# Strassen-Winograd in a conditional-LoRA kernel: one 512-wide product of two pairs is made by seven products of half the size

## What was changed

Product 3 of an even pair and of the following odd pair have the same right factor, B21. From pair 2 on, the two are stacked to a 2 x 2 block product of half the size, and seven products of 128 x 256 by 256 x 256 make them (six matmuls of 256 columns each). These 42 matmuls run in the even pair, where the 24 of 512 columns of both pairs are dropped. Half results are added in the banks c_ps and d_ps, with copies and three additions by ScalarE and VectorE; what belongs to the odd pair waits in SBUF (p2_b) and is added when m1 is taken. New left sums (y_sums, on GpSimd), six left parts of 256 columns, and four right factors made once come with it. The products 4 and 5 now put their left parts in the buffers of 0 and 1 (HOME), so those parts are made in the same pair, after products 0 and 1. The second pair's raw x has a buffer of its own. In the first two pairs the first products run their passes on the high part of the weight first, product 3 is put before the adapter product, B's scratch is saved before the next x is loaded, and 15 warming matmuls stand in place of 13.

```diff
+    QUARTER = HALF // 2
+    PLACE = (0, 1, 2, None, 3, 4, 5)
+    MADE = (1, 2, 0, None, 4, 5, 3)
+    HOME = (0, 1, 2, 3, 0, 1, 6)
+    OWN = tuple(range(NPROD))
+    A12_, S1_, S2_, S4_, S3_, A22_ = range(1, 7)
...
+        out_a = sb("out_a", [P, 2, HALF], F32)
+        t_parts = sb("t_parts", [P, 2, 2, 2, QUARTER], F32R)
+        out_b = sb("out_b", [P, 2, HALF], F32)
+        n_parts = sb("n_parts", [P, 2, 2, QUARTER], F32R)
+        x_raw1 = sb("x_raw1", [P, 2, K * C], F32)
+        y_sum = sb("y_sum", [P, 4, QUARTER], F32)
+        p2_b = sb("p2_b", [P, HALF], F32)
+        y_a22 = sb("y_a22", [P, 2, QUARTER], F32R)
...
+        def quarter(r, c):
+            return B21.rearrange("p (k o) -> p k o", k=KH)[:, 2 * r:2 * r + 2, c * QUARTER:(c + 1) * QUARTER]
+        B11_, B12_, B21_, B22_ = quarter(0, 0), quarter(0, 1), quarter(1, 0), quarter(1, 1)
+        T1_, T3_, T2_, N4_ = B11_, B12_, B22_, B21_
+        t1_parts = w_parts[3][:, :, 0:2, QUARTER:2 * QUARTER]
+        SMALL_RIGHT = ((T1_, t1_parts), (T3_, t_parts[:, 0, :, :, :]), (T2_, t_parts[:, 1, :, :, :]),
+                       (N4_, n_parts[:, :, :, :]))
+        def y_parts(n):
+            if n == A12_:
+                return x_hi[3][:, :], x_lo[3][:, :]
+            if n == A22_:
+                return y_a22[:, 0, :], y_a22[:, 1, :]
+            home, cols = {S1_: (4, 0), S2_: (4, 1), S3_: (5, 0), S4_: (5, 1)}[n]
+            cols = slice(cols * QUARTER, (cols + 1) * QUARTER)
+            return x_hi[home][:, cols], x_lo[home][:, cols]
+        def y_raw(n):
+            if n == A12_:
+                return x_raw[1][:, 0, HALF:2 * HALF]
+            if n == A22_:
+                return x_raw[0][:, 0, HALF + QUARTER:2 * HALF]
+            return y_sum[:, {S1_: 0, S2_: 1, S3_: 2, S4_: 3}[n], :]
...
+            load_w(B21[:, 0:1024], KH, 2, 0, b21_loaded[0])
+            load_w(B21[:, 1024:2048], KH + 2, 2, 0, b21_loaded[1])
             sp.dma_start(b_raw, b_t).then_inc(b_loaded, 16)
             sp.dma_start(scal[:, :], scalings).then_inc(scal_loaded, 16)
-            load_w(B21[:, 0:1024], KH, 2, 0, b21_loaded[0])
-            load_w(B21[:, 1024:2048], KH + 2, 2, 0, b21_loaded[1])
             sp.wait_ge(idx_loaded, 32)
             conds, adapters = picks(0)
             load_a(adapters, 0)
             load_w(B22, KH, KH, HALF, b22_loaded)
             load_w(B12, 0, KH, HALF, b12_loaded)
             load_wc(conds)
-
-            sp.wait_ge(x0_lo_ready, 4)
-            sp.wait_ge(xa_done, 1)
-            load_x(1, 0)
             for c in range(3):
                 for v, ready in enumerate((b_hi_ready, b_lo_ready)):
                     sp.wait_ge(ready, c + 1)
                     sp.dma_start(b_scratch[:, :, v, c * HALF:(c + 1) * HALF].rearrange("a r o -> (a r) o"),
                                  b_parts(c)[v].bitcast(F32)).then_inc(b_saved, 16)
+            sp.wait_ge(x0_lo_ready, 4)
+            sp.wait_ge(xa_done, 1)
+            load_x(1, 0)
             sp.wait_ge(b_saved, 96)
             load_b(adapters, 0)
             load_b(adapters, 1)
...
                 if loads_x:
-                    sp.wait_ge(x_lo_ready, 7 * p)
+                    if slot == 0:
+                        sp.wait_ge(x_lo_ready, 6 * p)
+                    else:
+                        sp.wait_ge(y_lo_ready, 6 * i)
                     sp.wait_ge(xa_done, p + 1)
                     load_x(p + 2, slot)
...
+            def small_product(bank, half, part, cols, right, opens):
+                y_hi, y_lo = y_parts(part)
+                for k in range(2):
+                    t = slice(cols * QUARTER + k * C, cols * QUARTER + (k + 1) * C)
+                    for lhs, v in ((y_hi, 0), (y_hi, 1), (y_lo, 0)):
+                        mm = nc.tensor.matmul(bank[:, half * QUARTER:(half + 1) * QUARTER], lhs[:, t], right[:, v, k, :],
+                                              start=opens and k == 0 and v == 0 and lhs is y_hi,
+                                              stop=k == 1 and lhs is y_lo, skip_group_check=True)
+                mm.then_inc(small_done, 1)
...
             def first_pair():
 
                 pe.wait_ge(x0_lo_ready, 1)
                 for kk in range(2):
                     for block in range(2):
                         for k in (2 * kk, 2 * kk + 1):
                             if block == 0:
-                                pe.wait_ge(w_lo_ready, k + 1)
+                                pe.wait_ge(w_hi_ready, k + 1)
                             elif k == 0:
                                 pe.wait_ge(x0_lo_ready, 2)
-                            mm = first_product(a_ps[1 - block], block, 0, k, True)
+                            first_product(a_ps[1 - block], block, 0, k, True, ((x_hi, 0), (x_lo, 0)))
+                        for k in (2 * kk, 2 * kk + 1):
+                            if block == 0:
+                                pe.wait_ge(w_lo_ready, k + 1)
+                            mm = first_product(a_ps[1 - block], block, 0, k, False, ((x_hi, 1),))
                         if kk == 1:
                             mm.then_inc(first_done, 1)
+                pe.wait_ge(x0_lo_ready, 3)
+                for kk in range(2):
+                    pe.wait_ge(w_hi_ready, 5 + kk)
+                    for k in (2 * kk, 2 * kk + 1):
+                        first_product(c_ps, 2, 3, k, True, ((x_hi, 0), (x_lo, 0)))
+                    pe.wait_ge(w_lo_ready, 5 + kk)
+                    for k in (2 * kk, 2 * kk + 1):
+                        first_product(c_ps, 2, 3, k, False, ((x_hi, 1),))
                 for s in range(4):
                     pe.wait_ge(x0_loaded[s], 16)
                 pe.wait_ge(a_loaded, 32)
                 xa_product(0, 0, 1)
-
                 pe.wait_ge(x0_lo_ready, 4)
+                pe.wait_ge(m5_ready, 1)
                 for k in range(KH):
-                    if k % 2 == 0:
-                        pe.wait_ge(w_lo_ready, 5 + k // 2)
-                    first_product(c_ps, 2, 3, k, True)
-                    if k == 0:
-                        pe.wait_ge(m5_ready, 1)
                     first_product(a_ps[0], 3, 3, k, False)
...
+            def even_pair(p, i):
+                pe.wait_ge(z_lo_ready, 4 * p - 4)
+                product(0, p, 1, lambda: final_z12(p))
+                pe.wait_ge(xa_lo_ready, 2 * p)
+                pe.wait_ge(a_loaded, 32 * (p + 2))
+                pe.wait_ge(x_loaded[1], 16 * i)
+                xa_product(0, 1, 0)
+                pe.wait_ge(x_loaded[0], 16 * (i + 1))
+                xa_product(1, 0, 2)
 
                 pe.wait_ge(z_sum_ready, 3 * p)
-                product(1, final_z12 if second else final_z21)
+                product(1, p, 1, lambda: final_z21(p))
+                pe.wait_ge(y_lo_ready, 6 * i - 5 + A12_)
+                small_product(d_ps, 0, A12_, 0, w_parts[3][:, :, 0:2, 0:QUARTER], True)
+                pe.wait_ge(y_lo_ready, 6 * i - 5 + S1_)
+                pe.wait_ge(small_lo_ready, 1)
+                small_product(c_ps, 1, S1_, 0, t1_parts, True)
 
                 pe.wait_ge(m1_ready, p + 1)
-                product(2, final_z21 if second else None)
-
-                product(3)
+                product(2, p, 1)
+                pe.wait_ge(p2_copied, 2 * i - 1)
+                small_product(c_ps, 0, A12_, 1, w_parts[3][:, :, 2:4, 0:QUARTER], False)
+                pe.wait_ge(y_lo_ready, 6 * i - 5 + S2_)
+                pe.wait_ge(small_lo_ready, 3)
+                pe.wait_ge(p2_added, 3 * i - 2)
+                small_product(d_ps, 0, S2_, 0, t_parts[:, 1, :, :, :], False)
+                pe.wait_ge(xa_lo_ready, 2 * p + 2)
+                pe.wait_ge(u2_ready, p + 1)
+                pe.wait_ge(b_sel_loaded[1], 64 * (p + 1))
+                low_rank(a_ps[0], 1, 0)
+                product(4, p, 1)
+                pe.wait_ge(y_lo_ready, 6 * i - 5 + S4_)
+                small_product(c_ps, 1, S4_, 0, w_parts[3][:, :, 2:4, QUARTER:2 * QUARTER], False)
+                pe.wait_ge(b_sel_loaded[0], 64 * (p + 1))
+                low_rank(c_ps, 0, 0).then_inc(lr11_done, 1)
+                pe.wait_ge(y_lo_ready, 6 * i - 5 + S3_)
+                pe.wait_ge(p2_added, 3 * i - 1)
+                small_product(d_ps, 0, S3_, 0, t_parts[:, 0, :, :, :], False)
+                pe.wait_ge(m5_ready, p + 1)
+                product(5, p, 1)
+                pe.wait_ge(y_lo_ready, 6 * i - 5 + A22_)
+                pe.wait_ge(small_lo_ready, 4)
+                pe.wait_ge(p2_added, 3 * i)
+                small_product(d_ps, 0, A22_, 0, n_parts[:, :, :, :], False)
+                low_rank(b_ps, 0, 1).then_inc(lr12_done, 1)
+                pe.wait_ge(z_sum_ready, 3 * p + 2)
+                low_rank(a_ps[0], 1, 1).then_inc(lr1_done, 1)
+                product(6, p, 1, lambda: final_z11(p))
+                final_z22(p)
+
+            def odd_pair(p, i):
+                pe.wait_ge(z_lo_ready, 4 * p - 4)
```

(256 more changed lines are left out.)

226 lines of the change are left out of this document (103 added, 123 removed).

## What the kernel has to compute

```python
x = x + einsum('bct,bcd->bdt', x, cond_weights[itok_cond])   # B=128, C=D=128, T=1024, 200 conditions
H = einsum('btd,od->bto', x, W)                              # W is 1024 x 1024
xa = einsum('btd,brd->btr', x, A[idx])                       # 8 adapters, rank 16
delta = einsum('btr,bor->bto', xa, Bm[idx]) * scalings[idx]
x = x + H + delta
```

## Where the time went without the edit

| | value |
|---|---|
| median time | 1544.98 us |
| profiled execution, its own time | 1544.44 us |
| span of its trace | 1542.6 us |
| PE busy | 1530.4 us, 99% |
| PEld (weight loads) busy | 1260.0 us, 82% |
| VectorE, ScalarE, GpSimd busy | 881.7, 630.3, 466.5 us (57, 41, 30%) |
| PE on the chain that ended last | 95% of the span |
| DMA | 151 GB/s over the span |

### Profiler output for the unedited kernel

How to read it: one execution, slowest core, us unless ns; L and a number is a source line. 1 busy time by engine, 2 the same in 40 slices (tenths; PEclk the granted TensorE clock), 3 DMA queues, 4 the chain that set the end, 5 groups by cost and what they waited for, 6 DMA issues and landing times.

```text
span 1542.6 us, 29247 instructions
## 1 busy us (share of the span) xinstructions
PE 1530.4 (99%) x8487; PEld 1260.0 (82%) x8487; DVE 881.7 (57%) x1172; ACT 630.3 (41%) x1232; POOL 466.5 (30%) x459
## 2 busy tenths in 40 slices
PE   8999999999999999999999999999999999999998
PEld 6788888888888888888888888888888888888887
DVE  7964655655555546556465565555654555655554
ACT  5543434434344434344343443433443434434342
POOL 5432332322322323323233232232232322323320
PEclk9999999999999999999999999999999999999999
DMA  7554445445454454454444544444545445444442
GB/s 273 178 155 155 126 146 181 133 150 151 142 159 148 146 165 126 150 180 134 152 127 147 178 137 145 152 142 158 151 145 166 122 150 180 135 150 127 148 150 82
DMA packets 119360, 232.99 MB, mean 151 GB/s; under 512 B 17842, under 2 KB 50612, under 8 KB 119348
## 3 DMA queue, kind: packets, MB, share of 16 engines
q1 hardware_dynamic: 118772, 231.81, 48.1%
q10 hardware_dynamic: 576, 1.05, 0.2%
HBM read 164.10 MB, written 68.68 MB: 151 GB/s over the span
## 4 chain that ended last, share of the span: by engine, by line
PE 95%; DVE 1%; issue 1%; DMA 1%; SPq 1%; ACT 0%; POOL 0%; DVEq 0%; ACTq 0%; POOLq 0%
PE a_ps L305 44%; PE b_ps L305 22%; PE c_ps L305 11%; PE xa_ps L314 4%; PE out_ps L329 4%; PE out_ps L331 4%; PE out_ps L330 4%; PE a_ps L321 2%; PE c_ps L321 1%; PE b_ps L321 1%; DMA wc_raw<-cond_w_dram 1%; DVE arena L697 0%; DVE x_lo L714 0%; DVE z_parts L738 0%; ACT w_parts L494 0%
## 5 line engine op out<-in xcount | busy, mean ns | idle before, releaser
L305 PE MATMUL a_ps<-w_parts,x_hi 128*128 128x512 f32 x2016 | 620.6, 389 | 0.0
L305 PEld LDWEIGHTS a_ps<-w_parts,x_hi 128*128 128x128 f32 x2016 | 378.4, 188 | 78.7
L305 PE MATMUL a_ps<-w_parts,x_lo 128*128 128x512 f32 x1008 | 392.1, 389 | 0.0
L305 PE MATMUL b_ps<-w_parts,x_hi 128*128 128x512 f32 x1008 | 315.6, 394 | 2.6 <-issue 2.6
L714 DVE TENSOR_TENSOR x_lo<-x_sum,x_hi 128x512 fp32r<-128x512 f32 x252 | 190.2, 755 | 115.7 <-ACT x_hi L515 115.6
L305 PEld LDWEIGHTS b_ps<-w_parts,x_hi 128*128 128x128 f32 x1008 | 187.5, 188 | 46.6 <-issue 9.0
L305 PEld LDWEIGHTS a_ps<-w_parts,x_lo 128*128 128x128 f32 x1008 | 189.2, 188 | 39.3
L305 PE MATMUL b_ps<-w_parts,x_lo 128*128 128x512 f32 x504 | 196.6, 390 | 0.0
L529 ACT CAST z_parts<-m 128x512 fp32r<-128x512 f32 x128 | 79.6, 622 | 279.2 <-DVE m L731 279.2
L888 POOL TENSOR_TENSOR wc_lo<-wc_raw,wc_hi 128x256 fp32r<-128x256 f32 x64 | 48.5, 758 | 464.3 <-ACT wc_hi L564 464.3
L731 DVE TENSOR_TENSOR m<-c_ps,m 128x512 f32<-128x512 f32 x64 | 44.2, 691 | 214.4 <-PE c_ps L321 214.4
(11 more groups left out here) (83 smaller groups left out, 1879.9 us busy)
## 6 DMA issues: line engine op xcount, KB each, us to landing
b_sel<-b_scratch SPq DMA_DIRECT2D x512, 128.0 KB, 2.7
out_dram<-arena SPq DMA_DIRECT2D x256, 256.0 KB, 2.9
x_raw<-x_t_dram SPq DMA_DIRECT2D x32, 1024.0 KB, 5.8
arena<-x_t_dram SPq DMA_DIRECT2D x31, 1024.0 KB, 4.9
a_sel<-a_t_dram SPq DMA_DIRECT2D x128, 128.0 KB, 5.0
wc_raw<-cond_w_dram SPq DMA_DIRECT2D x128, 64.0 KB, 3.2
arena<-w_t_dram SPq DMA_DIRECT2D x2, 1024.0 KB, 9.3
arena<-w_t_dram ACTq DMA_DIRECT2D x4, 256.0 KB, 5.2
```

The lines of the kernel that those rows point to most:

```text
L305: mm = nc.tensor.matmul(bank[:, :], lhs[s][:, t], w_parts[s][:, v, k, :], start=OPENS[s] and k == 0 and v == 0 and lhs is x_hi, stop=k == ...
```

## A guess before measuring

The prediction took TensorE to bound the kernel where the change acts; 12.4 us saved over 31 turns and 2 us in the first two pairs, together 14.4 us less, gave 1531 us, range 1523 to 1546.

## Timing with the edit

New time over old: 1.0117, so slower.

The changed kernel takes 1563.09 us (median of four runs, 1562.87 to 1564.55) beside 1544.99 us before: 18.1 us more, a ratio of 1.0117 with a 95% interval of 1.0105 to 1.0130. The forecast was 1531 us.

The account below looks back on a forecast made before the run.

Parts of the forecast that it names:

- the new dependences have slack: In the loop: parts of products 4 and 5 and additions on d_ps have a product of about 2.7 us in between.
- every matmul microsecond saved comes off the end: In the steady loop: TensorE busy for all 100.00 us, so matmul time saved shortens the kernel; other engines' extra work fits.
- The short matmuls: In the loop's turns: matmuls of 256 columns estimated at 0.120 us each, 42 added per turn, 5.04 us.
- The rival: Loads not hiding behind 256 columns: at 0.188 us each the turn grows 2.46 us, about 1621 us; slower had chance 0.17.
- The saving of a turn: Per turn of two pairs: 5.44 us dropped, 5.04 us added, 0.40 us saved; times 31 turns, 12.4 us.
- The beginning: First two pairs: reordering addresses PE's waits of 1.6 us for b_sel and 1.2 us for low weight parts; 2 us saved.

## Looking back

### Why the prediction was wrong

**The main cause.** In the odd pair, product 3 had stood between product 2 and the low-rank matmul that adds to the bank of product 2, and had hidden ScalarE's copy of that bank. The change took product 3 out of the odd pair and left only one other low-rank matmul, of 0.23 us, in between, while 1.06 us pass from the start of product 2's last matmul to the first matmul that can follow the copy. That matmul starts 0.61 us late (0.45 us of it show as idle time of PE), and the next one comes 0.34 us behind it in place of 0.227: 0.73 us a turn, 22.5 us in 31 turns. This was shown from both sides. The kernel before with products 2 and 3 exchanged in the odd pairs, and nothing else but the counts waited for, took 1568.7 us beside 1545.2, 23.5 us more, with the same 31 waits of together 13.9 us. The changed kernel with three final matmuls put over the copy, and VectorE's order fitted to it, took 1541.96 us, 21.1 us less than the 1563.1 of the change; with the matmuls moved and VectorE's order as it was, 1557.5 us, since another wait, for the low part of Z11, took the place of the first.

**The step that failed** is the one from "the new dependences have slack" to a gain in which every matmul microsecond saved comes off the end. The check went through the dependences that the change adds, and those do have slack: no row of PE's waits in the loop is for a left part or for an addition on d_ps. It did not go through the old dependences that the removed work had covered. The trace of the kernel before shows it: the copy of u ended 2.2 us before it was wanted (505.50 and 507.66 us), and product 3, which was to be dropped, is 2.7 us long.

**The short matmuls** were forecast at 0.120 us each and measure 0.119; their weight loads do hide behind them. The rival, that the load of 0.188 us by its record would bind, is refuted. For 512 columns the distance is 0.2267 us in the steady stretches of both kernels. The Trainium skill, TensorE: Matmul & The Clock Gate, section Back-to-back issue gap, gives 131 ns as the sustained distance at 512 columns and, for N columns, N/2.4 + 2.5 ns for a matmul by itself. The trace agrees with neither: its distances are nearer to N/2.4 + 13 ns at both widths.

**The saving of a turn** was put at 0.40 us, from 47.44 to 47.04. With the copy covered the turn was 47.23, so 0.21 us were saved, half of the forecast. Most of the missing part lies in long matmuls that come after short ones. The timeline of the changed kernel has product 5 between two runs of short ones:

```profile
520.42 0.64 PE L368 MATMUL b_ps<-w_parts,x_hi 128*128 128x512 f32 x2
...
523.20 0.88 PE L379 MATMUL d_ps<-n_parts,y_a 128*128 128x256 f32 x6
```

Its twelve matmuls take 2.78 us, 0.232 each, in place of 2.72. Over the three products that follow short runs, and the low-rank matmuls, this makes 0.14 us a turn, some 4 us in all. Why they are slower was not tried. Most of the rest is in the odd pair, where the matmul behind the covered copy still has its successor 0.27 us later (532.25 to 532.52 us) in place of 0.227.

**The beginning** was forecast 2 us shorter. It was so up to the adapter product of pair 1 (35.96 us in place of 38.02), and then 5.9 us were lost before the loop. PE first waits 1.8 us for VectorE's sum of Z12 of pair 0, which makes up nearly all of the 2 us again. It then comes 4.4 us ahead, because a wait of 2.6 us and the slower matmuls behind it, which the kernel before has at 56.62 us, do not occur:

```profile
60.96 0.39 PE L321 MATMUL b_ps<-b_sel,xa_t 128*128 128x512 f32 x1
56.60 0.39 PE L395 MATMUL b_ps<-b_sel,xa_t 128*128 128x512 f32 x1
```

(the low-rank matmul of pair 1, before and after), and loses 8.2 us from there, 6.2 of them in four waits for VectorE and ScalarE (1.5, 1.1, 0.7 and 2.9 us). The first comes before the small right factors are begun; the others fall into their making, which the prediction named and gave no time. GpSimd's four sums for these factors run beside VectorE, whose operations with two sources in SBUF then take 1.77 us in place of 0.70. With those sums cut to 8 of 256 columns the loop was entered 4.0 us earlier, and the kernel took 1558.8 us, 4.3 less than the changed one; the waits left were 1.5 and 1.7 us. Letting GpSimd begin earlier with the left sums before them gave nothing (1564.2 us). The Trainium skill, SBUF — State Buffer, section SBUF: two separate sides, says that an operation of VectorE with two sources in SBUF and one of GpSimd that reads SBUF exclude each other for their whole length. The trace agrees: VectorE's operations and GpSimd's sums (but for the first) start 1.69 us apart, while VectorE's sum with a source in PSUM takes 0.68 us beside the whole sums as beside the cut ones. The longest of the four waits, 2.9 us, is followed by matmuls at the lower clock level:

```profile
70.80 1.06 PE L368 MATMUL a_ps<-w_parts,x_hi 128*128 128x512 f32 x2
71.65 0.63 PE L368 MATMUL a_ps<-w_parts,x_lo 128*128 128x512 f32 x1
72.08 1.06 PE L368 MATMUL a_ps<-w_parts,x_hi 128*128 128x512 f32 x2
```

They start 0.43 us apart, and the granted clock from 71 to 73 us is 0.50, the level of 1.2 GHz. The kernel before has such a stretch too, behind its wait of 2.6 us (0.50 from 57 to 59 us), so this part is no loss against it. With the sums cut the clock stayed at 1.00, and some 1.5 of the 4.0 us come from that (3.73 us from that wait's end to the adapter product, and 2.25 with the sums cut).

**The sum as it came out:** of 18.4 us of span, 22.5 us are the bared copy, 3.9 us the beginning, some 4 us the slower long matmuls, and 12.4 us are saved by the products; 22.5 + 3.9 + 4 - 12.4 = 18.0. The bared copy's 22.5 us, from the starts of matmuls, lie between the 21.1 and 23.5 us of the two runs.

### What to carry to other kernels

When work is taken out of a saturated engine, ask of each piece what had been going on behind it: every copy or transfer that it had covered needs other cover of the same length. Count the time from the start of the last producing matmul to the first one that may use the bank again (1.06 us here), and count the independent matmuls in between. When work is moved into such a gap, follow its result through the order of work on the engines behind it, or the wait moves along.

### What the runs showed of the hardware that was not expected

- A matmul of 512 columns that had waited had its successor 0.34 us later in place of 0.227, so the wait that shows as 0.45 us of idle time cost 0.73 us. The first one behind the adapter product has the same 0.34 us without a wait, in both kernels.
- Long matmuls between runs of short ones start 0.232 us apart in place of 0.227, with PE busy throughout.
- Beside GpSimd's sums VectorE's operations with two sources in SBUF took 2.5 times as long as beside the same sums cut short (1.77 and 0.70 us), and one with a source in PSUM the same (0.68 us).
